# Edge logits of the attention rounds: a stored 0/1 matrix of the high index bits, picks copied to bf16 by ScalarE, four rows per transfer

### What is the reference?

```python
for l in range(L):                       # L = 3 rounds
    t = d @ W0_l
    z = h @ W1_l
    z_i = h @ W2_l
    e = leaky_relu(concatenate([z[src], z[dst], t], axis=1) @ Wa_l)[:, 0]
    m = segment_max(e, dst, num_segments=N)
    ex = exp(e - m[dst])
    denom = segment_sum(ex, dst, num_segments=N)
    h = relu(z_i + segment_sum(z[src] * (ex / denom[dst])[:, None], dst, num_segments=N))
```

### What does the change do?

The 0/1 matrix of the high bits (32 rows by all edges, bf16) is made once, in the first layer, and kept in HBM: the high bits are loaded as four segments on 32 partitions each, compared with the partition number in place by VectorE, in two halves, and stored. In the stage, three transfers per buffer load it onto three times 32 partitions in place of the broadcast high bits. Transfers carry four rows, not two, in three buffers as before. ScalarE copies the picks from PSUM to SBUF as bf16, and VectorE multiplies mask and picks, both bf16 in SBUF. One-hot matrices, picks and products have three buffers each, and VectorE builds the one-hot matrix of row p + 3 behind the product of row p. A wait for the mask's stores is added ahead of the first layer's last normalization.

```diff
+RL = 4
+SEG = EP // 4
+PICKS = 3
...
+        self.mask_d = self.dram("mask_d", [HP, EP], BF16)
...
-        lo_b, hi_b = sb("lo_b", [P, ROWS, 2, J], BF16), sb("hi_b", [PARTS * HP, ROWS, 2, J], BF16)
-        lo_hot, prod = sb("lo_hot", [P, 2, J], BF16), sb("prod", [PARTS * HP, 2, 2, HALF], BF16)
+        PH = PARTS * HP
+        lo_b, hi_mask = sb("lo_b", [P, ROWS, RL, J], BF16), sb("hi_mask", [PH, ROWS, RL, J], BF16)
+        lo_hot, picked = sb("lo_hot", [P, PICKS, J], BF16), sb("picked", [PH, PICKS, J], BF16)
+        prod = sb("prod", [PH, PICKS, J], BF16)
...
-        picks = lambda p: ps[0:PH, (p % 2) * 2 * BANK:(p % 2 + 1) * 2 * BANK].rearrange("p (h c) -> p h c", h=2)[:, :, 0:HALF]
+        pick_bank = lambda p: (0, 2, 6)[p % PICKS]
+        picks = lambda p: ps[0:PH, pick_bank(p) * BANK:(pick_bank(p) + 2) * BANK].rearrange("p (h c) -> p h c", h=2)[:, :, 0:HALF]
...
-                for q in range(P // 2):
-                    s = q % ROWS
+                for q in range(P // RL):
+                    s, c = q % ROWS, slice(RL * q * J, RL * (q + 1) * J)
                     if q >= ROWS:
-                        sp.wait_ge(self.hot_built.sem, hot0 + 2 * (q - ROWS + 1))
-                    sp.dma_start(lo_b[:, s].rearrange("p r j -> p (r j)"), row(self.lo_d, 2 * q, P)).then_inc(self.row_lo[s].sem, 16)
+                        sp.wait_ge(self.hot_built.sem, hot0 + RL * (q - ROWS + 1))
+                    sp.dma_start(lo_b[:, s].rearrange("p r j -> p (r j)"), self.lo_d.rearrange("(a n) -> a n", a=1)[:, c].to_broadcast(
+                        [P, RL * J])).then_inc(self.row_lo[s].sem, 16)
                     if q >= ROWS:
-                        sp.wait_ge(self.pick_read.sem, read0 + 2 * (q - ROWS + 1))
-                    sp.dma_start(hi_b[:, s].rearrange("p r j -> p (r j)"), row(self.hi_d, 2 * q, PH)).then_inc(self.row_hi[s].sem, 16)
+                        sp.wait_ge(self.pick_read.sem, read0 + RL * (q - ROWS + 1))
+                    for n in range(PARTS):
+                        sp.dma_start(hi_mask[n * HP:(n + 1) * HP, s].rearrange("p r j -> p (r j)"), self.mask_d[:, c]).then_inc(
+                            self.row_hi[s].sem, 16)
...
                 def hot(p):
...
+                    v.tensor_scalar(lo_hot[:, p % PICKS, :], lo_b[:, s, p % RL, :], self.iota_p[:, 0:1], None, ALU.is_equal).then_inc(
                         self.hot_built.sem, 1)
 
-                hot(0)
+                for p in range(PICKS):
+                    hot(p)
                 for p in range(P):
-                    if p + 1 < P:
-                        hot(p + 1)
...
-                    v.scalar_tensor_tensor(out=prod[:, p % 2], in0=hi_b[:, s, p % 2, :].rearrange("p (h c) -> p h c", h=2),
-                                           scalar=self.hi_p[0:PH, 0:1], in1=picks(p), op0=ALU.is_equal, op1=ALU.mult).then_inc(
+                    v.tensor_tensor(prod[:, p % PICKS, :], hi_mask[:, s, p % RL, :], picked[:, p % PICKS, :], ALU.mult).then_inc(
                         self.pick_read.sem, 1)
+                    if p + PICKS < P:
+                        hot(p + PICKS)
...
+            @block.scalar
+            def _(sc):
+                for p in range(P):
+                    sc.wait_ge(self.picked.sem, picked0 + p + 1)
+                    if p >= PICKS:
+                        sc.wait_ge(self.pick_read.sem, read0 + p - PICKS + 1)
+                    nc.scalar.copy(halves(picked[:, p % PICKS, :]), picks(p)).then_inc(self.pick_out.sem, 1)
...
-                    if p:
-                        add(p - 1)
+                    if p >= 2:
+                        add(p - 2)
+                add(P - 2)
                 add(P - 1)
...
+            hi_seg, hi32 = self.sb("hi_seg", [P, SEG], BF16), self.sb("hi32", [P, 1])
...
+                        part = SEG // 2
+                        cols = lambda s, n: slice(s * SEG + n * part, s * SEG + (n + 1) * part)
+                        for n in range(2):
+                            for s in range(4):
+                                sp.dma_start(hi_seg[s * HP:(s + 1) * HP, n * part:(n + 1) * part],
+                                             self.hi_d.rearrange("(a n) -> a n", a=1)[:, cols(s, n)].to_broadcast([HP, part])).then_inc(
+                                    self.hi_in[n].sem, 16)
+                        for n in range(2):
+                            sp.wait_ge(self.mask_made.sem, n + 1)
+                            for s in range(4):
+                                sp.dma_start(self.mask_d[:, cols(s, n)], hi_seg[s * HP:(s + 1) * HP, n * part:(n + 1) * part]).then_inc(
+                                    self.loaded.sem, 16)
...
+                            v.tensor_scalar(hi_seg[:, c], hi_seg[:, c], hi32[:, 0:1], None, ALU.is_equal).then_inc(self.mask_made.sem, 1)
```

More of the change, by code:

```diff
@@ L159, in __init__ @@
         self.hot_built, self.picked, self.pick_read = signal("hot_built"), signal("picked"), signal("pick_read")
+        self.pick_out, self.mask_made = signal("pick_out"), signal("mask_made")
+        self.hi_in = [Signal(ctx.enter_context(nc.semaphore(f"hi_in{n}"))) for n in range(2)]
         self.gathered = [Signal(ctx.enter_context(nc.semaphore(f"gathered{g}"))) for g in range(NG)]
@@ L1794, in row_logits @@
         nc, ps, v, sb = self.nc, self.ps, self.nc.vector, self.sb
-        lo_b, hi_b = sb("lo_b", [P, ROWS, 2, J], BF16), sb("hi_b", [PARTS * HP, ROWS, 2, J], BF16)
-        lo_hot, prod = sb("lo_hot", [P, 2, J], BF16), sb("prod", [PARTS * HP, 2, 2, HALF], BF16)
+        PH = PARTS * HP
+        lo_b, hi_mask = sb("lo_b", [P, ROWS, RL, J], BF16), sb("hi_mask", [PH, ROWS, RL, J], BF16)
+        lo_hot, picked = sb("lo_hot", [P, PICKS, J], BF16), sb("picked", [PH, PICKS, J], BF16)
+        prod = sb("prod", [PH, PICKS, J], BF16)
         v_end, v_b, v_next = sb("v_end", [P, J]), sb("v_b", [P, J]), sb("v_next", [P, 1])
         lo0, hi0 = [s.at for s in self.row_lo], [s.at for s in self.row_hi]
-        hot0, picked0, read0, total0 = self.hot_built.at, self.picked.at, self.pick_read.at, self.totalled.at
+        hot0, picked0, out0, read0, total0 = (t.at for t in (self.hot_built, self.picked, self.pick_out, self.pick_read, self.totalled))
         spread0, clear0 = self.v_spread.at, self.dve_done.at
-        PH = PARTS * HP
         stationary = self.u96[:].rearrange("p k h -> p (k h)")
-        picks = lambda p: ps[0:PH, (p % 2) * 2 * BANK:(p % 2 + 1) * 2 * BANK].rearrange("p (h c) -> p h c", h=2)[:, :, 0:HALF]
+        pick_bank = lambda p: (0, 2, 6)[p % PICKS]
+        picks = lambda p: ps[0:PH, pick_bank(p) * BANK:(pick_bank(p) + 2) * BANK].rearrange("p (h c) -> p h c", h=2)[:, :, 0:HALF]
         total = ps[:, 4 * BANK:6 * BANK].rearrange("p (h c) -> p h c", h=2)[:, :, 0:HALF]
-        row = lambda t, p, n: t.rearrange("(a n) -> a n", a=1)[:, p * J:(p + 2) * J].to_broadcast([n, 2 * J])
+        halves = lambda t: t.rearrange("p (h c) -> p h c", h=2)
         with nc.Block() as block:
@@ L1838, in hot @@
                 def hot(p):
[L1839 to L1843, removed]
+                    s = p // RL % ROWS
+                    dve.wait_ge(self.row_lo[s].sem, lo0[s] + 16 * (p // RL // ROWS + 1))
+                    if p >= PICKS:
+                        dve.wait_ge(self.picked.sem, picked0 + p - PICKS + 1)
+                    v.tensor_scalar(lo_hot[:, p % PICKS, :], lo_b[:, s, p % RL, :], self.iota_p[:, 0:1], None, ALU.is_equal).then_inc(
                         self.hot_built.sem, 1)
-                hot(0)
+                for p in range(PICKS):
+                    hot(p)
                 for p in range(P):
-                    if p + 1 < P:
-                        hot(p + 1)
[L1850 to L1854, removed]
-                    v.scalar_tensor_tensor(out=prod[:, p % 2], in0=hi_b[:, s, p % 2, :].rearrange("p (h c) -> p h c", h=2),
-                                           scalar=self.hi_p[0:PH, 0:1], in1=picks(p), op0=ALU.is_equal, op1=ALU.mult).then_inc(
+                    s = p // RL % ROWS
+                    dve.wait_ge(self.row_hi[s].sem, hi0[s] + 16 * PARTS * (p // RL // ROWS + 1))
+                    dve.wait_ge(self.pick_out.sem, out0 + p + 1)
+                    if p >= PICKS:
+                        dve.wait_ge(self.totalled.sem, total0 + p - PICKS + 1)
+                    v.tensor_tensor(prod[:, p % PICKS, :], hi_mask[:, s, p % RL, :], picked[:, p % PICKS, :], ALU.mult).then_inc(
                         self.pick_read.sem, 1)
+                    if p + PICKS < P:
+                        hot(p + PICKS)
                 dve.wait_ge(self.v_spread.sem, spread0 + 32)
@@ L1870, in add @@
                         last = nc.tensor.matmul(ps[:, (4 + h) * BANK:(4 + h) * BANK + HALF], self.row_sel[0:PH, P - 1 - p:2 * P - 1 - p],
-                                                prod[:, p % 2, h, :], start=p == 0, stop=p == P - 1, skip_group_check=True)
```

(44 more changed lines are left out.)

### What does the profiler show before the change?

How to read it: one execution, slowest core, us unless ns; L and a number is a source line. 1 busy time by engine, 2 the same in 40 slices (tenths; PEclk the granted TensorE clock), 3 DMA queues, 4 the chain that set the end, 5 groups by cost and what they waited for, 6 DMA issues and landing times. The chain is left out here.

```text
span 5253.8 us, 121054 instructions
## 1 busy us (share of the span) xinstructions
PE 3336.8 (64%) x44777; PEld 2778.3 (53%) x44778; DVE 3570.2 (68%) x7933; ACT 1233.4 (23%) x1847; POOL 2174.5 (41%) x2082
## 2 busy tenths in 40 slices
PE   0554444333599747699776998769963555019991
PEld 0343333322499722599625997249963555018881
DVE  3569998873655359755497554975543998458885
ACT  0111111111266410366303663026630000000000
POOL 0677777761111110411204111141114777877772
PEclk9765555556799879899898998889985555559995
DMA  3458888880377529677597774977743776444441
GB/s 67 105 156 258 258 252 278 261 259 13 129 280 284 183 73 263 229 282 279 167 254 228 281 284 168 258 233 276 284 165 105 219 221 211 135 130 125 123 117 45
DMA packets 475102, 1042.52 MB, mean 198 GB/s; under 512 B 79929, under 2 KB 261647, under 8 KB 443800
## 3 DMA queue, kind: packets, MB, share of 16 engines
q1 hardware_dynamic: 390488, 885.19, 52.3%
q0 software_dynamic: 66368, 119.17, 9.0%
q10 hardware_dynamic: 17856, 32.51, 1.6%
HBM read 816.33 MB, written 225.20 MB: 198 GB/s over the span
## 5 line engine op out<-in xcount | busy, mean ns | idle before, releaser
L733 POOL DMA_INDIRECT rows<-table,idx_now x1568 | 1578.6, 1007 | 522.7 <-issue 455.4
L1382 DVE TENSOR_TENSOR me<-hi_hot,e 128x2000 bf16<-128x2000 bf16 x720 | 820.6, 1196 | 625.0 <-DMA hi_hot<-m_d 507.7
L1410 ACT COPY mix<-ps 128x500 f32<-128x500 f32 x960 | 952.0, 1153 | 692.1 <-PE ps L1442 690.4
L1442 PEld LDWEIGHTS ps<-me,lo_hot 128*128 128x128 bf16 x28800 | 778.8, 96 | 78.7 <-DVE me L1382 39.2
L1442 PE MATMUL ps<-me,lo_hot 128*128 128x50 bf16 x28800 | 785.3, 186 | 48.0 <-DVE me L1382 36.3
L1458 PE MATMUL ps<-mix,y 128*128 128x240 f32 x3000 | 646.1, 369 | 1.3 <-issue 1.2
L1458 PEld LDWEIGHTS ps<-mix,y 128*128 128x128 f32 x3000 | 555.9, 190 | 36.4 <-issue 2.9
L1507 POOL DMA_INDIRECT agg<-by_item,to_node x120 | 158.6, 1321 | 890.9 <-ACT by_item L1399 854.3
L1063 DVE TENSOR_SCALAR lo_hot<-iota_l,lo_s 128x128 bf16<-128x128 bf16 x2400 | 411.7, 284 | 0.0
L1855 DVE SCALAR_TENSOR_TENSOR prod<-hi_b,hi_p,ps 96x784 bf16<-96x784 bf16 x384 | 391.4, 1020 | 4.0 <-PE ps L1880 2.1
L1209 PE MATMUL ps<-ident,rows 128*128 128x128 f32 x784 | 202.3, 409 | 298.3 <-DMA rows<-table,idx_now 291.0
(11 more groups left out here) (406 smaller groups left out, 4667.0 us busy)
## 6 DMA issues: line engine op xcount, KB each, us to landing
lo_hot<-l_d SPq DMA_DIRECT2D x240, 1280.0 KB
hi_hot<-m_d SPq DMA_DIRECT2D x240, 500.0 KB
l_d<-lo_hot SPq DMA_DIRECT2D x120, 640.0 KB
lo_b<-lo_d SPq DMA_DIRECT2D x192, 392.0 KB, 6.5
hi_b<-hi_d SPq DMA_DIRECT2D x192, 294.0 KB, 5.3
scan_d<-back SPq DMA_DIRECT2D x196, 256.0 KB, 3.8
ahead<-rows ACTq DMA_DIRECT2D x124, 256.0 KB
early<-ahead SPq DMA_DIRECT2D x124, 256.0 KB, 2.7
```

The source lines that it names most:

```text
L733: nc.gpsimd.indirect_dma_start(out=self.rows[:, t, :], out_offset=None, in_=table, in_offset=bass.IndirectOffsetOnAxis(ap=self.idx_now[:, ...
L1382: last = v.tensor_tensor(me[:, s, n], hi_hot[:, s], self.e3[:, n, ch * CI:(ch + 1) * CI].rearrange("p (n t) -> p n t", t=2).unsqueeze(2).t ...
L1410: nc.scalar.copy(mix[:, g % 2, :, :, b * BI:(b + 1) * BI].rearrange("p h r i -> p i h r"), ps[:, at:at + BI * HIREL].rearrange("p (i h r) ...
L1442: last = nc.tensor.matmul(ps[:, at:at + HIREL], lo_hot[:, s, item, :], me[:, s, part, item // 2, :, item % 2], start=part == 0, stop=part ...
```

### What were the times without the change?

| | before |
|---|---|
| measured time, median of 3 (lowest, highest) | 5259.72 us (5256.49, 5260.69) |
| the profiled execution: time, span | 5255.57 us, 5253.8 us |
| VectorE busy in the span | 3570.2 us (68%) |
| TensorE busy, weight loads | 3336.8 us (64%), 2778.3 us (53%) |
| ScalarE busy | 1233.4 us (23%) |
| HBM read, written | 816.33 MB, 225.20 MB |

### Did it help?

New time over old: 1.0072, so slower.

| | before | after |
|---|---|---|
| median of 17 runs each, us (lowest, highest) | 5255.97 (5246.42, 5262.94) | 5292.06 (5262.71, 5317.04) |
| ratio, 95% interval | | 1.0072 (1.0059 to 1.0086) |
| span of the profiled execution, us | 5253.8 | 5295.2 |
| the three logits stages, us | 177.9, 182.8, 180.2 | 192.9, 184.0, 184.0 |

The change made the kernel slower by 36 us. A stage is counted from its first one-hot matrix to the sum that closes it. In the two profiled executions the stages together are 20 us longer, and the first layer's block with the row gathers, where the mask is now made, is 22 us longer; together that is the 41 us between the spans, within a microsecond.

A forecast was written before the change was run, and what follows sets the result against it. Loads were taken to stay the logits stages' bound, with longer packets making them faster: 100 us saved on 384 rows, less 5 us for the mask, 95 us in sum, giving 5165 us, range 5085 to 5255.

The forecast's parts named there:

- loads end last there: Second round's logits stage: loads, 343 KB per row, already end last at 1.39 us per row and stay the bound.
- VectorE's work per row: Logits stage: product from 1.02 us to 0.43 us by reading bf16 from SBUF, 0.85 us together with the one-hot matrix.
- ScalarE's copy: Logits stage: copy of 784 contiguous columns, about 0.82 us by the rows of 128 and 512 columns.
- the 254 GB/s: Load rate read in the second round's logits stage at share 1.02; packets twice as long were expected to improve on it.
- the merge stage's 365 GB/s: Merge stage with long rows: 281 GB/s at share 0.77, 365 if full, which would give 0.96 us per logits row.
- 1.13 us per row, 100 us saved: Logits stages: row time taken for the longer packets, saving 0.26 us on each of 384 rows.
- the loads of the low bits: Logits stage: one-address loads, said probably not to reach the merge stage's rate, so 1.13 us per row was taken.
- 5 us, hidden beside the row gathers: Mask built once beside GpSimd's row gathers, which take as long; estimated cost 5 us.
- The rival of the forecast: Loads keep 254 GB/s, rows 1.39 us, mask and larger first transfers add 12 us: 5272 us; chance of slower 0.10.

### Why was the prediction wrong?

**The measured outcome and its main cause.** The kernel became slower by 36 us (5255.97 to 5292.06 us, ratio 1.0072, 1.0059 to 1.0086), because making the mask costs some 30 us and the stages that it was made for did not get shorter. They did not because both kernels' stages are bound by loads at about 250 GB/s, and that rate is set by high-bit transfers that cover 96 of 128 partitions, which the change left as they were (three times 32 in place of 96). With 128 rows of another matrix in place of the mask, loaded by one transfer onto 128 partitions, 14 per cent more bytes, the changed kernel took 5129.4 us (0.9768 of before), the loads moved 416 GB/s and the stages took 132 us each in place of 184 to 193; with that same transfer cut to 96 partitions it took 5287.5 us, at 242 GB/s. No run loads the mask itself onto 128 partitions at that rate: the one that tried, with a source of four copies of its 32 rows, took 5828.8 us, because that transfer ran on four engines.

**What bounds the stage.** The prediction said that loads end last there, at a transfer share of 1.02, and that was right, though in the kernel before by a thin margin (VectorE waited 7.8 of 160 us for them). VectorE's work per row fell (product 558 ns in place of 1020), ScalarE's copy took 807 ns where 820 were forecast, and none of it showed: VectorE waited 47.3 us of 140 for low bits.

**The step that failed.** The prediction took the 254 GB/s for a matter of packet length, and scaled it toward the merge stage's 365 GB/s: 1.13 us per row, 100 us saved. Twice the packet length gave 250 GB/s and 1.44 us per row, a little worse than the 254 and 1.39 before. The merge stage differs in something the forecast did not look at, the destination: its two loads cover 128 partitions. The prediction also doubted the loads of the low bits, 128 copies of one row. Reading them from 128 different rows changed nothing (5297.9 us, 248 GB/s), and beside a transfer onto 128 partitions those one-row loads landed in 8.6 us, beside one onto 96 in 14.4.

**The cause also stands without the change.** With nothing edited in the kernel before but the high bits' destination, 128 partitions for 96, it took 5225.3 us against 5250.2 (0.9949, 0.9933 to 0.9966): the row fell to 1.29 us, VectorE's pace, and the rate rose to 314 GB/s although 14 per cent more was loaded.

**Narrow destinations elsewhere.** The Trainium skill's "SBUF — State Buffer", "Door 1: The DMA port swizzle", says that the rate of transfers depends on how many of 16 ports the partitions reach, and that 32 or 64 partitions reach eight and 128 all sixteen. For loads the runs agree in direction: the eight mask-making loads, of 32 partitions each, took some 1860 ns in the median for 25,088 bytes, 13.5 bytes per ns, where loads onto 128 partitions moved 6272 bytes in 239 ns, 26.2 bytes per ns. For stores they do not: the first three stores of the mask, out of 32 partitions each, took some 950 ns for the same length, 931 at best. The page gives no measured rate for 96 partitions, and by its table of ports partitions 0 to 95 reach all sixteen, so the count of ports alone does not account for the slow loads here. It says nothing of narrow and wide loads in one queue; here the mixture moved 242 GB/s against 416, and the wide load landed in 14.4 us, the narrow one in 12.7. Which transfer engine meets which at a partition no record here names, so that part of the mechanism is not shown.

**The mask-making was mis-sized.** Forecast: 5 us, hidden beside the row gathers. Added alone to the kernel before it cost 30 us (ratio 1.0051, 1.0036 to 1.0066), and in the changed kernel the block of the gathers grew from 40.1 to 62.2 us. Its eight loads and eight stores of 784 KB each are 12.8 million bytes. At the 254 GB/s that the forecast had read in the stage they take 51 us, an estimate, more than the whole block had been; they share the transfer engines with the gathers, and with these they kept them at a share of 0.99 and 249 GB/s for 58 us. The last gather issues 6 us later than before, and its packets and the stores' run on for 17 us behind it. The rival of the forecast, loads that stay at 254 GB/s with 12 us of added work and 5272 us in all, was the case that came, with the added work under-sized.

**What stays open.** The stages of the profiled execution are 20 us longer in sum, 15 of them in the first round. The changed kernel's runs spread over 54 us and the kernel before's over 17. With only the mask-making added, whose stages have the old code, the three took 547 us, 6 more than before; in the five profiled executions with the changed stage and loads onto 96 partitions, or three times 32, from whatever source, they took 548 to 564. So the changed stage was somewhat longer in each, but how much of the 20 us belongs to the change is not settled. The 30 us that the mask-making cost alone are also more than the 22 by which its block grew, within the interval.

### What carries over to other kernels?

A transfer share of 1.0 says that the transfer engines have no pause, not that they move what they can: put GB/s and ns per packet beside the best stage of the same kernel, and compare the destinations. Where loads are the limit, try them onto all 128 partitions, even with rows that nobody reads; here one load of 96 slowed the full ones beside it. Before work is hidden beside other work, divide its bytes by the rate that the trace shows. Before an engine is relieved, see which wait ends last, and find what sets that wait's rate by one edit of it alone.

### What did the runs show of the hardware that was not expected?

- Adding 14 per cent of unused bytes to the loads made them faster in sum: 351,232 bytes per row in 1.44 us, 401,408 bytes in 0.98 us (80 us for 81.5 rows).
- A load whose source had a leading dimension of four (four copies of 32 rows) had four packets under way for most of the time, kept the transfer share at 0.46 and cost 537 us against the changed kernel, though its packets were quick (248 ns).
- While VectorE compared 12,544 columns in 3.49 us, the gather that GpSimd was issuing took 4.21 and 3.73 us in place of 1.00. The Trainium skill's "SBUF — State Buffer", "SBUF: two separate sides", tells of a port pair that VectorE's fast modes and GpSimd hold in turn; the two timeline rows agree with it, each gather ending 0.1 to 0.9 us behind the comparison, and cost at most 6 us here.
- That comparison ran at 3.6 columns per ns (12,544 in 3.49 us), the one-hot of 784 columns at 1.9 (416 ns), though both compare bf16 with a number per partition. A fixed time of 0.21 us per instruction and one pace of 3.8 columns per ns would give both, an estimate from these two times; no run here tests it.
